# Reciprocal roots of two sets of variances: ScalarE's root and VectorE's reciprocal against a power on GpSimd

**Profiler page.** The page is one execution under the profiler, slowest core; times in us unless marked ns, Lnnn a source line. Parts: engine busy times, 40 slices in busy tenths (PEclk is TensorE's granted clock), DMA queues, the critical chain, the costliest instruction groups (busy, mean ns, idle before and its releaser), DMA issues. The chain is left out here.

```text
span 1924.9 us, 24538 instructions
## 1 busy us (share of the span) xinstructions
PE 1497.9 (78%) x8583; PEld 882.8 (46%) x8596; DVE 1319.4 (69%) x2468; ACT 1000.8 (52%) x1929; POOL 215.3 (11%) x485
## 2 busy tenths in 40 slices
PE   3595557879999998598088979982888695999697
PEld 2364333335555554343074445651555442555365
DVE  5665994458988885747842356658899585874586
ACT  4374883425666666239622256541222161666697
POOL 3000000002323223000000020000000002333000
PEclk9698667978999999799589989995999795999899
DMA  5000002651323210200001000000000064440000
GB/s 102 1 7 14 1 1 100 196 153 42 95 69 89 81 36 2 95 0 0 0 1 77 0 14 1 1 16 30 1 1 1 29 146 126 78 59 3 1 17 28
DMA packets 48426, 82.35 MB, mean 43 GB/s; under 512 B 12125, under 2 KB 35422, under 8 KB 46214
## 3 DMA queue, kind: packets, MB, share of 16 engines
q1 hardware_dynamic: 46534, 77.31, 14.6%
q0 software_dynamic: 768, 2.10, 0.9%
q10 hardware_dynamic: 1008, 1.44, 0.3%
HBM read 59.30 MB, written 21.39 MB: 42 GB/s over the span
## 5 line engine op out<-in xcount | busy, mean ns | idle before, releaser
L868 ACT ACTIVATE l1a_pt<-l1a_st_ps 128x384 f32<-128x384 f32 (+1 forms) x384 | 179.0, 531 | 128.9 <-PE l1a_st_ps L773 127.2
L940 DVE TENSOR_REDUCE l1a_top<-l1a_s_ps 128x2 f32<-128x768 f32 (+3 forms) x256 | 199.4, 818 | 39.0 <-PE l1a_s_ps L753 36.6
L717 POOL TENSOR_SCALAR_AFFINE_SELECT l1a_pt<-l1a_pt 128x256 f32<-128x256 f32 x256 | 101.4, 410 | 501.1 <-ACT l1a_pt L868 501.1
L773 PE MATMUL l1a_st_ps<-l_qs,l_ks 98*128 98x512 bf16 (+3 forms) x512 | 115.0, 306 | 11.5 <-ACT l1a_pt L868 10.0
L747 PE MATMUL l1a_s_ps<-l_ks,l_qs 96*128 96x384 bf16 (+3 forms) x512 | 109.4, 318 | 17.0 <-DVE l1a_top L940 9.5
L868 ACT ACTIVATE l3a_pt<-l3a_st_ps 128x384 f32<-128x384 f32 (+1 forms) x192 | 90.1, 535 | 61.7 <-PE l3a_st_ps L773 60.4
L940 DVE TENSOR_REDUCE l3a_top<-l3a_s_ps 128x2 f32<-128x768 f32 (+3 forms) x128 | 99.7, 820 | 26.7 <-PE l3a_s_ps L753 25.7
L788 PE MATMUL l1a_o_ps<-l1a_pt,l_v 128*32 128x512 f32 (+3 forms) x1024 | 83.1, 443 | 5.1 <-DVE l1a_o L974 5.1
L1435 DVE CUSTOM_DVE_ANT_0 l2a_probs<-l2a_s_ps,bias_table 128x512 f32<-128x512 f32 (+3 forms) x128 | 56.1, 487 | 38.6 <-PE l2a_s_ps L1307 38.2
L747 PE MATMUL l3a_s_ps<-l_ks,l_qs 96*128 96x384 bf16 (+3 forms) x256 | 57.4, 330 | 24.4 <-PEq L240 22.1
L747 PEld LDWEIGHTS l1a_s_ps<-l_ks,l_qs 96*128 96x128 bf16 x512 | 44.6, 101 | 58.6 <-DVE l1a_top L940 19.8
(11 more groups left out here) (482 smaller groups left out, 3612.5 us busy)
## 6 DMA issues: line engine op xcount, KB each, us to landing
l_ks<-k SPq DMA_DIRECT2D x192, 64.0 KB, 2.2
l_qs<-q SPq DMA_DIRECT2D x192, 64.0 KB, 2.2
q<-l1p_parts SPq DMA_DIRECT2D x16, 384.0 KB, 2.9
k<-l1p_parts SPq DMA_DIRECT2D x16, 384.0 KB, 2.9
l_ks<-k SPq DMA_DIRECT2D x48, 128.0 KB, 4.6
l_qs<-q SPq DMA_DIRECT2D x48, 128.0 KB, 7.0
q<-l3p_parts SPq DMA_DIRECT2D x8, 384.0 KB, 3.9
k<-l3p_parts SPq DMA_DIRECT2D x8, 384.0 KB, 5.7
```

What stands on the lines that cost most here:

```text
L717: pool.affine_select(out=tiles, in_=tiles, compare_op=ALU.is_ge, fill=0.0, base=0, pattern=[[0, 2], [1, P]], channel_multiplier=-1).then_i ...
L773: ins = pe.matmul(st_ps[:, n % 3, lo:lo + (TPB - kb) * P], ks[0:ROWS + 2, at[0], at[1], kb * P:(kb + 1) * P], qs[0:ROWS + 2, at[0], at[1], ...
L868: act.activation(pt[:, p % NB, i % 2, lo:hi], st_ps[:, n % 3, 0:hi - lo], ACT.Exp).then_inc(exped, 1)
L940: ins = dve.tensor_reduce(col[:, :, qb], s_ps[:, slot:slot + 2, lo:hi], AX.X, ALU.max, negate=True)
```

**Old kernel.**

| | before |
|---|---|
| device time, median of 3 | 1933.13 us |
| device time of the profiled execution | 1926.63 us |
| its span | 1924.9 us |
| TensorE matmuls busy | 1497.9 us (78%) |
| VectorE busy | 1319.4 us (69%) |
| ScalarE busy | 1000.8 us (52%) |
| GpSimd busy | 215.3 us (11%) |
| TensorE's granted clock, mean | 0.886 |

**Task.**

```python
# attention of layer 2: each head's output, 16 heads of 32 values
o = _layernorm(o, eps=1e-05) * (1 - lambda_init)     # (x - m) / sqrt(v + eps), over the head's 32 values
# feed-forward of layer 4
def layernorm(x, w, b, eps=LN_EPS):
    mu = jnp.mean(x, axis=-1, keepdims=True)
    var = jnp.mean((x - mu) ** 2, axis=-1, keepdims=True)
    return (x - mu) * jax.lax.rsqrt(var + eps) * w + b
h = layernorm(_gelu(x @ Wq_fc.T), ln_w, ln_b)        # 1024 wide
y = h @ Wq_proj.T
```

**Change tried.** The four roots of layer 2's attention and the eight of the last feed-forward leave ScalarE, and the reciprocals after them leave VectorE. In their place GpSimd raises the variances to the power -0.5, elementwise, with a tile of -0.5 as the exponents. In the attention the power stands in GpSimd's stream after the masks of a fixed pair, four pairs into the next sequence.

```diff
@@ attend_flow, GpSimd @@
+                def root(b):
+                    if b == 0:
+                        pool.wait_ge(blank, 1)
+                    if b >= 1:
+                        pool.wait_ge(scaled, TPB * b)
+                    pool.wait_ge(var_ready, CPB * (b + 1))
+                    pool.tensor_tensor(g_rstd[:], g_var[:], half_less[:], ALU.pow).then_inc(std_ready, 1)
+
+                if maps == 2:
+                    pool.memset(half_less[:], -0.5).then_inc(blank, 1)
                 for p in range(NP):
...
+                    if maps == 2 and p - 4 >= PB and (p - 4) % PB == 0:
+                        root((p - 4) // PB - 1)
+                if maps == 2:
+                    root(BATCH - 1)
@@ attend_flow, ScalarE @@
-                def root(b):
-                    act.wait_ge(var_ready, CPB * (b + 1))
-                    act.activation(g_std[:], g_var[:], ACT.Sqrt).then_inc(std_ready, 1)
...
-                    if p in scale_at:
-                        root(scale_at[p])
@@ attend_flow, VectorE @@
-                def reciprocal_root(b):
-                    if b >= 1:
-                        dve.wait_ge(scaled, TPB * b)
+                def head_scale(b):
                     dve.wait_ge(std_ready, b + 1)
-                    g_steps(dve.reciprocal(g_rstd[:], g_std[:]))
                     g_steps(dve.tensor_scalar(g_rstd[:], g_rstd[:], 1.0 - w["lambda_init"], None, ALU.mult))
@@ ffn3 @@
+            @block.gpsimd
+            def _(pool):
+                pool.memset(half_less[:], -0.5).then_inc(half_set, 1)
+                pool.wait_ge(half_set, 1)
+                for p in range(NP):
+                    pool.wait_ge(var_ready, p + 1)
+                    if p >= 1:
+                        pool.wait_ge(normed_ready, 2 * p)
+                    pool.tensor_tensor(rstd[:], var[:], half_less[:], ALU.pow).then_inc(inverted, 1)
...
                 def normalise(p):
-                    dve.wait_ge(std_ready, p + 1)
-                    dve.reciprocal(rstd[:], std[:]).then_inc(inverted, 1)
                     dve.wait_ge(inverted, p + 1)
...
-                def root(p):
-                    act.wait_ge(var_ready, p + 1)
-                    act.activation(std[:], var[:], ACT.Sqrt).then_inc(std_ready, 1)
...
                     if s < NP:
                         gelu(s, 1)
-                        root(s)
```

More of the change, by code:

```diff
@@ L612, in attend_flow @@
             g_var = s.sb("g_var", [P, TPB, heads])
-            g_std = s.sb("g_std", [P, TPB, heads])
+            half_less = s.sb("half_less", [P, TPB, heads])
             g_rstd = s.sb("g_rstd", [P, TPB, heads])
@@ L1037, in _ @@
                     if maps == 2 and p - 1 in scale_at:
-                        reciprocal_root(scale_at[p - 1])
+                        head_scale(scale_at[p - 1])
                     if maps == 2 and p + 1 in output_at:
@@ L2653, in ffn3 @@
         bn, mv = s.sb("bn", [P, 2, 2, 6]), s.sb("mv", [P, 2, 2])
-        var, std, rstd = s.sb("var", [P, 2]), s.sb("std", [P, 2]), s.sb("rstd", [P, 2])
+        var, half_less, rstd = s.sb("var", [P, 2]), s.sb("half_less", [P, 2]), s.sb("rstd", [P, 2])
         ht = s.sb("ht", [P, 2, HT, PAIR])
@@ L2662, in ffn3 @@
             s.sem("xlo_ready"))
-        f_done, gelu_ready, counted, aggregated, var_ready, std_ready, inverted, normed_ready = (
+        f_done, gelu_ready, counted, aggregated, var_ready, half_set, inverted, normed_ready = (
             s.sem("f_done"), s.sem("gelu_ready"), s.sem("counted"), s.sem("aggregated"), s.sem("var_ready"),
-            s.sem("std_ready"), s.sem("inverted"), s.sem("normed_ready"))
+            s.sem("half_set"), s.sem("inverted"), s.sem("normed_ready"))
         h_turned, ht_ready, hi_ready, rest_ready, mid_ready, lo_ready = (
```

**Predicted.** It took ScalarE, VectorE and TensorE as nearly full in the last feed-forward, TensorE limiting after the change. Gains of 4.2 us there and 4.5 us in the attention made 8.7 us, discounted a little to 1925.5 us; range 1918 to 1934.

**Effect.** Run time went up by 1.6%.

The kernel after takes 1961.5 us (median of 4 runs, 1955.76 to 1963.21) against 1929.97 us before, timed side by side: ratio 1.016, 95% interval 1.0125 to 1.0195. It is 31 us slower, 1.6%, where 8 us less was forecast.

The account below looks back on a forecast made before the run.

Parts of the forecast that it names:

- The price of the power: Attention tail: the power on 64 elements takes as long as load, root and reciprocal, about 1.3 us; no gain.
- the addition that it scaled for comparison: GpSimd's plain addition, 0.72 us for 256 elements; 0.18 us for 64 if a power were as cheap, perhaps many times that.
- a dear power: On GpSimd: some 4 us for 64 elements, 1 us for two; kernel about 1940 us; slower by over 0.5%: chance 0.07.
- its slow case: With the power at some 4 us, VectorE waits each sequence, the tail grows 3 us, feed-forward steps gain nothing.
- The attention's gain: Layer 2's attention: three interruptions of ScalarE by load, root and load vanish, 3 x 1.5 = 4.5 us gained.
- The feed-forward's gain: Last feed-forward: both table loads per step vanish, TensorE becomes the limit, 4.2 us gained.
- the load ahead of the root: Last feed-forward: this 1.28 us table load is over before the variance arrives and costs nothing.
- VectorE, which I called nearly full: Last feed-forward: ScalarE, VectorE and TensorE all nearly full in a step of 14.1 us.
- The term 0.6 us x 7: Last feed-forward: TensorE's 0.60 us wait ahead of the turns comes back at seven loads between steps, 4.2 us.

**Why the prediction was wrong.**

**The price of the power was mis-sized, and it is the main cause.** This is the step that failed. I let the power on 64 elements a partition take about 1.3 us in the tail, the time of load, root and reciprocal there, and counted no wait on the three inside the stream. The four took 10.55 us each. With GpSimd multiplying in the same place (0.32 us) and the feed-forward left as it was, the kernel took 1920.7 us; with the power there, 1963.9 us; before, timed beside both, 1929.4 us. Raising 32 of the 64 elements gave 5.43 us and 1945.3 us. So the time follows the price of the power, 0.159 us an element, four times over. The forecast had no row for it; the addition that it scaled for comparison, 0.72 us for 256 elements, gives 2.8 ns an element, 57 times too little. I did name a dear power as the way to the slow side, but put it at 4 us and 1940 us, too low to reach the result.

The Trainium skill, page "GPSIMD Engine Reference", section "Engine selection", names VectorE for elementwise additions and products, with GpSimd about 2 times slower for two inputs. For the addition the trace is near it: 0.72 us on GpSimd for 256 elements, 0.44 us on VectorE for an addition of that size (the attention of before), a ratio of 1.6. That ratio does not carry over to the power in the same form of instruction, which the trace has at 10.55 us for a quarter of the elements.

**Slack that was not there.** The forecast's sum let the power stand inside the stream without a wait; its slow case had VectorE wait for it, but not TensorE for the masks. Both came: VectorE, 8.65 us for its factors, with TensorE behind it 9.31 us for the maxima; and TensorE through the masks that stand behind the power in GpSimd's own stream. Taking VectorE's wait away alone, by letting the power write a tile nobody reads, brought the kernel only to 1947.2 us, and each of three sequences still lost 7.7 to 9.0 us. So the hold on the masks is enough to stop the stream. VectorE's wait alone, with the masks free, was tested nowhere inside the stream; behind the last sequence, where there are no masks, VectorE waited for the whole power, 10.73 us. After each stop TensorE's matmuls ran in part at 1.2 GHz.

**The attention's gain was right in kind and too small.** I took 1.5 us for each of three interruptions by ScalarE's table loads, from TensorE's wait behind them, 4.5 us in all, and nothing for the tail. With the multiplication the kernel was 8 us faster than before (5 to 11.4 by the interval). In three traces with the old attention TensorE waited 1.5 us after each of the nine interruptions, and yet one cost 1.0 us where the granted clock stayed at full and 2.6 to 4.0 us where it fell behind the wait, as it did five times; a single wait shows neither. The tail gave back about 1 us.

**The feed-forward's gain was a third of what I took.** The mechanism held in the main: the table load ahead of the Gelu vanished, and TensorE became the fullest engine, 50.9 of 54.9 us in four steady steps. That the load ahead of the root had cost nothing is read from the trace before, where it was over 0.5 us ahead of the root; no run takes away one load alone, and the root's going also let ScalarE's last copy of the split begin 1.7 us ahead of the variance instead of 0.3 us behind it. VectorE, which I called nearly full, was busy for only 47.1 of 56.5 us. The term 0.6 us x 7 was too large in both factors. With its power alone changed the kernel took 1926.9 us, 1.2 us less than before (ratio 0.9994, interval 0.998 to 1.0008). A steady step gave back 0.42 us, since the power on two elements takes 0.69 us, 0.33 us more from variance to scaled rows than root and reciprocal (0.97 against 0.64 us); with a multiplication in its place a step gave back 0.66 us. And only five of the seven stretches between variances were shorter: the second, where TensorE's first products ran at its lower clock (5.28 against 2.75 us), took 15.2 us with and without the load, and the last grew by 0.33 us.

The Trainium skill, page "ScalarE: Activation LUTs", section "What ACT_TABLE_LOAD costs", gives about 1283 ns for a load and about 1380 ns for a drain with it. The trace has the first, 1.28 us, and not the second: in the kernel before one load ran from 1848.88 to 1850.16 us and its Gelu began at 1850.18 us. By that page's figures, as an estimate, each vanished switch would have freed twice as much of ScalarE's time; the measurement decides against it.

**What to carry to other kernels.**

An elementwise operation on GpSimd has no common price: before a function is moved there, get a row of that very function at that very size, or bound it from above, and ask what the change would be worth at that bound. An in-order engine that already has a small part in every step (here the masks) is not free for a long instruction, even if it is busy 11% of the time; the gap that counts is the one between two of its jobs, and with the multiplication in the power's place GpSimd idled 0.7 to 2.7 us between the masks around it, where the power needs 10.55. Removing a table load pays only what the next limit leaves, so look for that engine's own wait first.

**What the runs showed of the hardware.**

- The power on GpSimd costs 0.69, 5.43 and 10.55 us for 2, 32 and 64 elements on 128 partitions, a straight line of 0.159 us an element. With a constant 0.01 in place of the variances it took 10.57 us, so these two kinds of data made no difference here.
- TensorE's granted clock: behind an interruption by two table loads each followed by the same wait of 1.5 us, its mean over the next 8 us was 1.00 in four places of three traces, 0.79 in four and 0.57 in one. Behind the three stops inside the stream of the kernel after it was 0.58, 0.71 and 0.70 over the 6.6 to 7 us in which TensorE worked again.
- VectorE's scaling of 64 factors, 0.18 to 0.20 us alone, took 0.38 to 0.41 us where GpSimd's masks started with it at the end of a power. The runs do not isolate why.
